# Adding the causal mask of the row maximum on TensorE and copying the attention output on ScalarE in a Trainium2 decoder layer

**Trace summary.** The page is one execution under the profiler, slowest core; times in us unless marked ns, Lnnn a source line. Parts: engine busy times, 40 slices in busy tenths (PEclk is TensorE's granted clock), DMA queues, the critical chain, the costliest instruction groups (busy, mean ns, idle before and its releaser), DMA issues. The chain is left out here.

```text
span 1332.9 us, 18064 instructions
## 1 busy us (share of the span) xinstructions
PE 1165.2 (87%) x6681; PEld 626.0 (47%) x6681; DVE 976.3 (73%) x2195; ACT 624.5 (47%) x838; POOL 183.0 (14%) x165
## 2 busy tenths in 40 slices
PE   6854999999999999964999389999986799999997
PEld 3521233333333333243788112333335489898997
DVE  4474999898899988145799489999918466767675
ACT  1320245756756666841443015666653334444442
POOL 2223111021021100153000430500004000000000
PEclk9785799999999999986999559999987899999999
DMA  6215066920000000030110583200011000000000
GB/s 241 83 60 101 24 69 78 111 30 1 2 2 1 1 1 1 1 132 28 48 48 1 61 98 44 84 1 2 1 50 56 1 1 1 16 1 17 1 16 17
DMA packets 43928, 51.19 MB, mean 38 GB/s; under 512 B 7002, under 2 KB 39258, under 8 KB 43834
## 3 DMA queue, kind: packets, MB, share of 16 engines
q1 hardware_dynamic: 43834, 49.97, 19.2%
HBM read 37.83 MB, written 11.53 MB: 37 GB/s over the span
## 5 line engine op out<-in xcount | busy, mean ns | idle before, releaser
L583 ACT ACTIVATE self_probs<-self_scores 128x1024 f32<-128x1024 f32 (+3 forms) x320 | 273.3, 894 | 199.7 <-PE self_scores L537 198.3
L611 DVE TENSOR_REDUCE self_piece_max<-self_max 128x1 f32<-128x512 f32 x384 | 249.9, 685 | 24.2 <-PE self_max L522 22.8
L522 PE MATMUL self_max<-stack_k,stack_q 96*128 96x512 bf16 (+3 forms) x640 | 209.7, 368 | 21.2 <-DVE self_piece_max L611 8.7
L611 DVE TENSOR_REDUCE cross_piece_max<-cross_max 128x1 f32<-128x512 f32 x256 | 160.6, 683 | 25.2 <-PE cross_max L522 24.5
L583 ACT ACTIVATE cross_probs<-cross_scores 128x1024 f32<-128x1024 f32 x128 | 124.6, 1021 | 108.9 <-PE cross_scores L537 108.8
L537 PE MATMUL self_scores<-stack_q,stack_k 98*128 98x512 bf16 (+3 forms) x640 | 170.7, 351 | 4.3 <-DMA stack_q<-self_shift 3.0
L522 PEld LDWEIGHTS self_max<-stack_k,stack_q 96*128 96x128 bf16 x640 | 61.9, 98 | 202.8 <-DVE self_piece_max L611 104.3
L548 PE MATMUL self_out<-self_probs,V 128*17 128x512 f32 (+3 forms) x1280 | 149.7, 540 | 2.4 <-ACT self_probs L583 2.1
L607 DVE CUSTOM_DVE_ANT_0 self_junk<-self_max,causal_sb 128x128 bf16<-128x128 f32 (+3 forms) x256 | 120.8, 484 | 21.3 <-PE self_max L522 19.8
L1270 ACT ACTIVATE o_tok<-ph 128x512 f32<-128x512 f32 x96 | 57.5, 599 | 143.7 <-PE ph L92 137.5
L92 PE MATMUL py<-w_first,hid_first 128*128 128x256 f32 x384 | 108.7, 283 | 5.7 <-DVE x_sb L1332 5.7
(11 more groups left out here) (209 smaller groups left out, 1772.1 us busy)
## 6 DMA issues: line engine op xcount, KB each, us to landing
stack_q<-qparts SPq DMA_DIRECT2D x96, 64.0 KB, 8.6
stackx<-xparts SPq DMA_DIRECT2D x24, 256.0 KB, 10.9
stack_k<-kparts SPq DMA_DIRECT2D x18, 256.0 KB, 14.3
qparts<-parts SPq DMA_DIRECT2D x8, 384.0 KB, 2.5
kparts<-parts SPq DMA_DIRECT2D x8, 384.0 KB, 2.5
xparts<-xparts_sb SPq DMA_DIRECT2D x8, 384.0 KB, 2.7
cross_raw<-in_w SPq DMA_DIRECT2D x4, 768.0 KB, 4.9
n_raw<-in_w SPq DMA_DIRECT2D x6, 512.0 KB, 4.4
```

The costliest lines, as they stand in the source:

```text
L522: mm = nc.tensor.matmul(slot[:, 0:pc["w"]], pc["lhsT"], pc["rhs"], start=True, stop=True)
L583: nc.scalar.activation(probs[:, i % 3, 2 * pair:2 * pair + 2, st["off"]:C], ps[:, 2 * pair:2 * pair + 2, st["off"]:C], ACT.Exp, scale=SCAL ...
L611: ins = nc.vector.tensor_reduce(to, slot[:, 0:pc["w"]], AX.X, ALU.max)
```

**Timings so far.**

| | before |
|---|---|
| median of three runs | 1334.6 us |
| span of the profiled execution | 1332.9 us |
| TensorE matmul busy, whole span | 1165.2 us (87%) |
| VectorE busy, whole span | 976.3 us (73%) |
| ScalarE busy, whole span | 624.5 us (47%) |
| 200 to 240 us (self-attention): TensorE, VectorE, ScalarE busy | 38.40, 37.34, 23.60 of 40 us, granted clock 1.00 |
| 480 to 520 us (self-attention) | 39.63, 34.87, 27.48 of 40 us, granted clock 1.00 |
| 860 to 900 us (cross-attention) | 39.31, 38.18, 25.76 of 40 us, granted clock 1.00 |
| a single score product of 128 x 128, 200 to 500 us | 219 ns mean |
| load of the identity matrix, from issue to landing | 8.1 us |
| copies of the output on VectorE | 16 in self-attention, 16 in cross-attention |

**Computes.**

```python
q = _apply_rope(proj(WQ_w, WQ_b), cos, sin)
k = _apply_rope(proj(WK_w, WK_b), cos, sin)
scores = jnp.einsum('bhqd,bhkd->bhqk', q, k) / jnp.sqrt(d_k)
causal = jnp.tril(jnp.ones((T, T), dtype=bool))
scores = jnp.where(causal[None, None, :, :], scores, -jnp.inf)
attn = jax.nn.softmax(scores, axis=-1)
out = jnp.einsum('bhqk,bhkd->bhqd', attn, v)
```

**Patch.** The pieces on the diagonal get a second product, the 128x128 identity in bf16 times a bf16 triangle (0 on and below the diagonal, -1e30 above), accumulated into the last 128 columns of the slot; VectorE then takes a plain maximum of every piece. The triangle is loaded in the first stage behind the identity, and GpSimd turns both to bf16 there before its first subtraction; the 128x512 mask load ahead of the stacks is gone. In both attentions the copy of the unit's output moves from VectorE to ScalarE, in its order behind the exponentials of the next unit's first step. The small VectorE memset that freed the slot of a turn is gone: the slot is free with the shift itself.

```diff
@@ first stage, SyncE and GpSimd
                         sp.dma_start(ident[:], identity).then_inc(consts_in, 16)
+                        sp.dma_start(tri[:], causal).then_inc(consts_in, 16)
...
                         pool.wait_ge(s_ones, 5)
+                        pool.wait_ge(consts_in, 32)
+                        nc.gpsimd.tensor_copy(ident_b[:], ident[:]).then_inc(s_ones, 1)
+                        nc.gpsimd.tensor_copy(tri_b[:], tri[:]).then_inc(s_ones, 1)
 
                         for n in range(len(units)):
                             pool.wait_ge(p2_ready, n + 1)
...
@@ attention, TensorE
                             def side_item(item):
-                                n = uses[0]
-                                uses[0] += 1
+                                n = len(freed)
                                 if n >= SB:
-                                    pe.wait_ge(side_read, n - SB + 1)
+                                    pe.wait_ge(*freed[n - SB])
...
-                                    mm = nc.tensor.matmul(slot[:, 0:pc["w"]], pc["lhsT"], pc["rhs"], start=True, stop=True)
+                                    mm = nc.tensor.matmul(slot[:, 0:pc["w"]], pc["lhsT"], pc["rhs"], start=True, stop=not pc["diag"])
+                                    if pc["diag"]:
+                                        mm = nc.tensor.matmul(slot[:, pc["w"] - P:pc["w"]], ident_b[:], tri_b[:], start=False, stop=True)
...
                                 mm.then_inc(side_ready, 1)
+                                reads[0] += item[0] != "turn"
+                                freed.append((shift_ready, item[1] + 1) if item[0] == "turn" else (side_read, reads[0]))
@@ attention, ScalarE
                                     nc.scalar.activation(probs[:, i % 3, 2 * pair:2 * pair + 2, st["off"]:C],
                                                          ps[:, 2 * pair:2 * pair + 2, st["off"]:C], ACT.Exp,
                                                          scale=SCALE).then_inc(probs_ready, 1)
+                                if i and steps[i - 1]["last"]:
+                                    output_copy(steps, i - 1)
+                            output_copy(steps, len(steps) - 1)
+
+                        def output_copy(steps, i):
+                            u = steps[i]["unit"]
+                            act.wait_ge(probs_used, i + 1)
+                            if u >= 2:
+                                act.wait_ge(inverse_ready, u - 1)
+                            nc.scalar.copy(acc_sb[:, u % 2], po[:]).then_inc(acc_copied, 1)
@@ attention, VectorE
-                                    if pc["diag"]:
-                                        ins = nc.vector.tensor_tensor_reduce(out=junk[:, n % SB, 0:pc["w"]], in0=slot[:, 0:pc["w"]],
-                                                                             in1=causal_sb[:, C - pc["w"]:C], scale=1.0, scalar=LOW,
-                                                                             op0=ALU.add, op1=ALU.max, accum_out=to)
-                                    else:
-                                        ins = nc.vector.tensor_reduce(to, slot[:, 0:pc["w"]], AX.X, ALU.max)
-                                    ins.then_inc(side_read, 1)
+                                    nc.vector.tensor_reduce(piece_max[:, u % 2, pc["row"], pc["at"]:pc["at"] + 1], slot[:, 0:pc["w"]],
+                                                            AX.X, ALU.max).then_inc(side_read, 1)
...
-                                    dve.wait_ge(shift_ready, u + 1)
-                                    nc.vector.memset(mark[:], 0.0).then_inc(side_read, 1)
...
-                                for item in thirds[i][0] + thirds[i][1]:
-                                    side_item(item)
-                                if 1 <= i <= len(steps) and steps[i - 1]["last"]:
-                                    u = steps[i - 1]["unit"]
-                                    dve.wait_ge(probs_used, i)
-                                    nc.vector.tensor_copy(acc_sb[:, u % 2], po[:]).then_inc(acc_copied, 1)
-                                for item in thirds[i][2]:
+                                for item in thirds[i][0] + thirds[i][1] + thirds[i][2]:
                                     side_item(item)
@@ self-attention, loads
-                    pairs = [(causal_sb[:], causal)] if not loads else []
+                    pairs = []
```

More of the change, by code:

```diff
@@ L134, in decoder_layer @@
         maskx = sb(top, "maskx", [MT, P], BF16)
+        ident_b = sb(top, "ident_b", [P, P], BF16)
+        tri_b = sb(top, "tri_b", [P, P], BF16)
         consts_in = sem("consts_in")
@@ L155, in decoder_layer @@
                 whole = sb(stage, "whole", [P, 2, C])
+                tri = sb(stage, "tri", [P, P])
                 mk = sb(stage, "mk", [DK, MP])
@@ L211, in _ @@
                         sp.wait_ge(s_mk_out, 16 * len(PAIRS))
-                        sp.wait_ge(consts_in, 16)
+                        sp.wait_ge(consts_in, 32)
                     @block.gpsimd
@@ L229, in _ @@
                             nc.gpsimd.tensor_tensor(parts[:, n % 2, 2], rest[:, n % 2], parts[:, n % 2, 1], ALU.subtract).then_inc(p3_ready, 1)
+                        pool.wait_ge(s_ones, 7)
                     @block.tensor
@@ L348, in _, with attention @@
                                 nc.vector.tensor_tensor(mk_parts[:, 2], mk_rest[:], mk_parts[:, 1], ALU.subtract).then_inc(mk3, 1)
-            def attention(tag, scope, plans, flag, ones_rows, loads, pieces, o_of, causal_sb):
+            def attention(tag, scope, plans, flag, ones_rows, loads, pieces, o_of, causal):
                 probs = sb(scope, f"{tag}_probs", [P, 3, GH, C])
@@ L360, in attention @@
                 shift = sb(scope, f"{tag}_shift", [UR, 2, 2, P], BF16)
-                junk = sb(scope, f"{tag}_junk", [P, SB, C], BF16) if causal_sb is not None else None
                 inverse = sb(scope, f"{tag}_inverse", [P, 2, C // P, GH])
-                mark = sb(scope, f"{tag}_mark", [P, 1])
                 ps = psum(scope, f"{tag}_scores", [P, GH, C])
@@ L468, in _ @@
                     def _(pool):
-                        ones_ahead = NC if causal_sb is not None else len(ones_rows)
+                        ones_ahead = NC if causal else len(ones_rows)
                         for n, ap in enumerate(ones_rows[0:ones_ahead]):
@@ L489, in program @@
                                                             pattern=[[0, GH], [1, P]], channel_multiplier=-1).then_inc(probs_masked, 1)
-                        if causal_sb is not None:
+                        if causal:
                             either(pool, program)
@@ L505, in program @@
                         def program(steps, works, first_of, before, thirds, diag_before):
-                            uses, loaded = [0], [0]
+                            loaded, reads, freed = [0], [0], []
                             nc.tensor.matmul(po[:], zeros[:, 0:P], zeros[:], start=True, stop=True)
                             def side_item(item):
-                                n = uses[0]
-                                uses[0] += 1
+                                n = len(freed)
                                 if n >= SB:
-                                    pe.wait_ge(side_read, n - SB + 1)
+                                    pe.wait_ge(*freed[n - SB])
                                 slot = pm[:, n % SB]
@@ L519, in side_item @@
                                         loaded[0] += 1
-                                    if causal_sb is None and item[2] == 0:
+                                    if not causal and item[2] == 0:
                                         pe.wait_ge(s_set, item[1] + 1)
-                                    mm = nc.tensor.matmul(slot[:, 0:pc["w"]], pc["lhsT"], pc["rhs"], start=True, stop=True)
+                                    mm = nc.tensor.matmul(slot[:, 0:pc["w"]], pc["lhsT"], pc["rhs"], start=True, stop=not pc["diag"])
+                                    if pc["diag"]:
+                                        mm = nc.tensor.matmul(slot[:, pc["w"] - P:pc["w"]], ident_b[:], tri_b[:], start=False, stop=True)
                                 elif item[0] == "turn":
@@ L594, in program @@
                         def program(steps, works, first_of, before, thirds, diag_before):
-                            uses = [0]
+                            uses, reads = [0], [0]
                             def side_item(item):
@@ L604, in side_item @@
                                     pc = works[u]["pieces"][item[2]]
-                                    to = piece_max[:, u % 2, pc["row"], pc["at"]:pc["at"] + 1]
-                                    if pc["diag"]:
-                                        ins = nc.vector.tensor_tensor_reduce(out=junk[:, n % SB, 0:pc["w"]], in0=slot[:, 0:pc["w"]],
```

(19 more changed lines are left out.)

**After the run.** New time over old: 0.998, so close to no change.

The changed kernel takes 1330.6 us (median), the kernel before 1334.1 us over the same comparisons: a ratio of 0.998 with a 95% interval of 0.9971 to 0.9988, so 0.12 to 0.29% faster. I had forecast 1340.5 us, slower. One of the 20 executions of the changed kernel took 3838 us; it is left out of the ratio.

A forecast was written before the change was run, and what follows sets the result against it. The prediction took TensorE to bound both attentions, held up by VectorE mainly at a unit's end. It summed -13 + 19 + 1 - 0.4 to about +6.5 us and forecast 1340.5 us, range 1329 to 1352.

The forecast's parts named there:

- TensorE is the bound, VectorE holds it up at a unit's end: Both attentions: TensorE runs without holes in plain steps; VectorE's 0.69 us copy at a unit's end makes it stand 0.38 and 0.26 us.
- Relief from the copy, and from freeing the slot of the transposed maxima earlier, 13 us: Both attentions: 8 us back in 16 self units, 5 us in 16 cross units; with the earlier freed slot, 13 us.
- The added products, 19 us: TensorE, 256 more products of 128 columns: at least 15 us, 26 us if weight loads don't hide, taken as 19 us.
- strongest way to the other side: Added products vanish in TensorE's waits for VectorE, only some 5 us show, time 1328 us; faster was given 0.28.
- The first stage, about 1 us for GpSimd's later start: First stage: GpSimd's first subtraction slips about 4 us behind constants and conversions; double buffers pass on perhaps 1 us.
- The 0.4 us that the prediction gave back for the dropped mask load: Mask load ahead of the stacks: dropping it gives 0.4 us back.

**Why the prediction of a slower kernel was wrong.**

**The cause of the measured outcome.** The change is two changes with opposite signs. Moving the output copy from VectorE to ScalarE gains about 9.5 us: with it alone the kernel took 1323.7 us against 1333.2 us, ratio 0.9927 (0.9913 to 0.9941). Adding the mask on TensorE, with all else that the change does, loses about 7 us: with the copy left on VectorE the kernel took 1339.9 us, ratio 1.0044 (1.0029 to 1.0059). What is left of the two is the measured 0.2%, 1330.6 us. The prediction had both halves with the right sign; it was wrong on which is larger, because it priced the added products at about twice what they cost.

**TensorE is the bound, VectorE holds it up at a unit's end: right.** The prediction read that from a plain step without holes and from two holes of TensorE, 0.38 and 0.26 us, behind VectorE's 0.69 us copy. With the copy moved, and nothing else, self-attention fell from 450.5 to 443.4 us. In the ten units from the third to the twelfth, all at full granted clock, it gained 5.8 us, and the delay ahead of the products for the row maxima, counted from start to start, fell by as much (15.0 to 9.2 us). At the first unit's end a fall of the granted clock to 0.5 for 3.4 us, which both traces with the copy on VectorE have and the four without it do not, was gone as well; the prediction did not see that part.

**Relief from the copy, and from freeing the slot of the transposed maxima earlier, 13 us: right in kind, near in size.** It was counted as 0.5 us for each of 16 self units, 0.35 us for each of 16 cross units (5.6 us, written down as 5). Self-attention gained 7.1 us by the copy, cross-attention 3 to 4 us (a middle unit went from 12.01 to 11.75 us, which is 0.26 and not 0.35, and two of the last three became 0.28 us longer). The plain maxima and the earlier slot together gave at most 2.0 us more of self-attention (443.4 against 441.4 us, both with the copy on ScalarE and without the added products). That makes 12 to 13 us. One loss was overlooked: the last units of self-attention have no products for a later unit's row maxima beside them, ScalarE carries them, and its copy now stands between two exponentials. With the copy on VectorE the exponentials of the unit that follows run through:

```profile
551.53 3.77 ACT L583 ACTIVATE self_probs<-self_scores 128x1024 f32<-128x1024 f32 x4 [1.27 <-PE self_scores L537]
...
552.34 0.69 DVE L644 COPY self_acc<-self_out 128x512 f32<-128x512 f32 x1 [16.17 <-PE self_out L548]
```

and after they are parted:

```profile
551.73 1.94 ACT L592 ACTIVATE self_probs<-self_scores 128x1024 f32<-128x1024 f32 x2 [1.27 <-PE self_scores L546]
...
553.56 0.59 ACT L604 COPY self_acc<-self_out 128x512 f32<-128x512 f32 x1
554.02 1.06 ACT L592 ACTIVATE self_probs<-self_scores 128x1024 f32<-128x1024 f32 x1
```

From the reciprocal at 529.5 us to the last one the stage takes 46.6 us before (529.51 to 576.15) and 48.7 us after (529.45 to 578.18), 2.1 us longer. Kernels that differ in the copy's engine alone put its part at 1.7 us (46.6 us before, 48.4 us with the copy alone moved) and 1.8 us (46.9 us with the copy back on VectorE, 48.7 us in the changed kernel).

**The added products, 19 us: the step that failed.** These are the products of identity and triangle that put the mask into the scores. The prediction took 0.06 us as the least that one of the 256 costs, 15 us in all, allowed 0.10 us for a weight load that would not hide, 26 us in all, and settled on 19 us, 74 ns each, with some in waits. Without the products the kernel took 1322.1 us, 8.5 us less than with them, and its self-attention 441.4 us in place of 451.2 us: 9.8 us, 41 ns for each of the 240 products in that stretch. Two parts of the term were off. The weight load hides even behind so short a product: each adds 58 to 59 ns from start to start, so the 240 fill 14 us and none of the room up to 26 us was needed. And about 4 us of those fall where TensorE waits for VectorE to free a PSUM slot anyway: its busy time in the stage grew by 12.9 us and its idle time shrank by 3.0 us. With 9.8 us in place of 19 the prediction's own sum is -13 + 9.8 + 0.6 = -2.6 us, and 1334.1 - 1330.6 = 3.5 us was measured. (The sum as written, -13 + 19 + 1 - 0.4, is +6.6 us; from 1334.6 us that gives 1341.2 and not the 1340.5 us forecast, a slip that changes nothing here.) The forecast's strongest way to the other side, products lost in TensorE's waits so that 5 us of them show, had the right direction and took it too far.

**The first stage, about 1 us for GpSimd's later start: nothing measurable.** With GpSimd's wait for the constants and its two conversions moved behind the eighth subtraction the kernel took 1330.6 us, the same as the changed one. In two other traces with the wait in place the stretch from VectorE's first operation to GpSimd's last subtraction was 83.7 and 83.4 us, against 84.1 us before, although GpSimd's first subtraction came 2.5 us later in the changed kernel (24.7 against 22.2 us; the forecast had about 4). In the changed kernel's own profiled execution that stretch was 88.4 us, which looked like the price of the wait and is not found in the others. The 0.4 us that the prediction gave back for the dropped mask load has no row behind it, and no run isolates it.

**What stays open.** How the 2.0 us divide between the plain maxima, the earlier freed slot of the transposed maxima and the dropped mask load was not tried, and some of it may be chance, as each of the two stage lengths comes from one trace. Nor was a copy on ScalarE in all units but the last three, which by the 1.7 to 1.8 us above might keep the gain without the loss.

**What to carry to other kernels.**

When a change moves work off one engine and adds work to another, price the two halves apart and run them apart: here a gain of 9.5 us and a loss of 7 us nearly hid each other, and the better kernel was the one with half of the change (1323.7 against 1330.6 us). The cost of a short matmul in a stream is the distance to the next start, not its row's duration nor a guess about its weight load; and an engine with slack over the whole stage can be the bound in its last few units. And a wait that is shorter than what is left of the row before it shows in no idle figure: here, over ten units, idle time told 3.7 us of the copy's gain of 5.8 us, and distances between starts told all of it.

**What the runs showed of the hardware.**

A matmul of 128 x 128 x 128 in bf16 that accumulates into a PSUM slot right behind the product that opened it costs 58 to 59 ns from start to start at full granted clock (its row says 0.22 us), weight load included, behind products of 128, 256, 384 or 512 columns. I had expected up to 0.10 us.

The masked maximum, with its separate read of the accumulator (83 ns a row), is hardly dearer on VectorE than the plain one. From start to start it takes 606 ns at 512 columns, the plain one 597 ns. With the copy on ScalarE in both, plain maxima in place of the 256 masked ones, and no small memset behind each turn, lowered VectorE's busy time over the whole kernel from 958.5 to 955.0 us and self-attention from 443.4 to 441.4 us. The fall from 976.3 to 955.4 us between the kernel before and the changed one is nearly all copies.

Short waits of TensorE went with a lower clock. At the end of the first unit it stood 0.63, 0.27 and 0.27 us with the copy on VectorE (0.62, 0.20 and 0.20 us in the second trace of that kind), and the granted clock fell from 1.00 to 0.5, which is 1.2 GHz, for 3.4 us; with the copy on ScalarE it stood 0.27 us at most at a time there, and the clock stayed at 1.00 in four traces of four. Eight value products took 1.91 us at 0.5 and 1.05 us at 1.00. The order of events is what the traces show; no run varied the waits alone.

The copy of 128 x 512 f32 out of PSUM took 0.69 us on VectorE and 0.59 us on ScalarE. The Trainium skill, on the page "VectorE: DVE Perf Modes", section "Specifications", places ScalarE closer to PSUM and VectorE closer to SBUF; the two rows agree with that order, but they do not show that the placement is the reason.
